# Handing x1 to the image layout by 96 row transfers inside SBUF instead of a store to DRAM and a load back

## The chip, the cores and the metric

The kernel runs on the 8 cores of one Trainium2 chip. All cores run one program, and a core's role (window attention, or attention over pooled keys) is read from an input and picks the branches. The metric is device time in microseconds of the slowest core. Most executions agree within some 0.3 to 0.5%.

## The reference, cut to what matters

```
x = x + L0(group_norm(x))            # x: (2, 384, 96, 96) float32
x = x + L1(group_norm(x), offset)    # this x, after layer 0, is called x1 in the kernel
# L0: half of the heads attend in 2x2 windows, half attend from all 9216 pixels to 2304 pooled keys;
#     each half is projected and has a bias added, and the halves are joined along the channels
# L1: channels in positions of 8; each position is shifted by its rounded offset (zeros outside),
#     then a 5x5 depthwise kernel made of the offset's remainder; separable, so two 96x96 matrices do both
```

Each core ends with 96 of the 384 channels of one batch element: it projects its heads' output into these channels, adds x, normalises by groups of 12 channels and convolves.

## The kernel before, in words

The end of the program, which the change touches, has two stages, each a block of its own with one instruction stream for each engine. A block ends with a drain and a meeting of all five engines (line 1238 in the trace for the block of the projection), so no engine starts the next stage before the last one has issued everything in this one.

**Projection** (`output_projection`). Channels lie on 96 partitions, pixels along them, in six chunks `c` of 1536 pixels, which are 16 image rows of 96. SyncE issues the loads of `xb` (the core's own x, L1272) and of `att_late` (attention output, L1263) in turn, then the load of `taps` (the matrices of the convolution, L1276), all on its one queue. ScalarE splits the attention output into a high half (L1289), GpSimd and VectorE make the low half (L1310, L1339), TensorE multiplies (L1327), ScalarE takes the product out of PSUM (L1302), VectorE adds it into `xb` (L1352, four additions per chunk) and gathers statistics (L1357, L1359). After the four additions of a chunk SyncE stores that chunk as x1 to DRAM (L1280): six stores of 96 runs of 6144 bytes.

**Convolution** (`displaced_convolution`). Image rows lie on 96 partitions: `xc[y, n, c, x]` with four pieces `n` of 24 channels. SyncE loads two small constants (L1410, L1411), waits for the six stores, then loads `xc` piece by piece (L1414, L1416); each load reads 2304 runs of 384 bytes. Meanwhile VectorE, with a matmul of TensorE and a root of ScalarE between, turns the statistics into a mean and a scale for each group (L1513 to L1532). VectorE normalises piece `n` into `xcn` (L1501, `normalise`), after a wait for that piece. TensorE makes for each of 12 positions 16 products (eight channels, two matrices, L1442 and L1453), with a copy by ScalarE between; VectorE adds `xc` to the result (L1509) and SyncE stores it (L1420, L1425).

The order of the work is written out by hand; semaphores carry the dependences.

Of the kernel before, what the change touches and what calls it, by code (L numbers as in the profile page):

```python
# [1218 lines left out]
                    step(TILES - 1)  # L1219


def output_projection(nc, roles, x_mine, att_dram, att_early, w_out_sb, bias, xb, x1_saved, x1_dram, x1_stats, taps_dram, taps, taps_in):

    f32, f16 = mybir.dt.float32, mybir.dt.float16
    ALU, ACT = mybir.AluOpType, mybir.ActivationFunctionType
    HD = att_dram.shape[0]
    CHUNKS, TOK = xb.shape[1], xb.shape[2]
    M = w_out_sb.shape[2]
    EARLY = att_early.shape[1]
    LANES, IMW, WN, STAT = 96, 96, 4, 512  # L1230
# [7 lines left out]
    with ExitStack() as ctx:  # L1238
# [8 lines left out]
        y = sb("y", [M, YR, WIN])  # L1247
# [12 lines left out]
        @block.sync  # L1260
        def _(sp):
            def load(c):
                sp.dma_start(att(c), att_dram[:, c * TOK:(c + 1) * TOK].rearrange("(t p) n -> p t n", p=LANES)).then_inc(att_in[c], 16)  # L1263

            with sp.If(roles["sync"] == HIGH):  # L1265
                for c in range(EARLY):
                    load(c)
            with sp.If(roles["sync"] == LOW):
                for c in range(EARLY):
                    sp.sem_inc(att_in[c], 16)  # L1270
            for c in range(CHUNKS):
                sp.dma_start(xb[:, c, :], x_mine[:, c * TOK:(c + 1) * TOK]).then_inc(x_in[c], 16)  # L1272
                if c + EARLY < CHUNKS:
                    load(c + EARLY)

            sp.dma_start(taps[:, :, :, :], taps_dram).then_inc(taps_in, 16)  # L1276
            for c in range(CHUNKS):

                sp.wait_ge(added, WN * (c + 1))
                sp.dma_start(x1_dram[:, c * TOK:(c + 1) * TOK], xb[:, c, :]).then_inc(x1_saved, 16)  # L1280

        @block.scalar
        def _(act):
# [75 lines left out]
            nc.vector.bn_aggr(x1_stats[:, :], stats[:, :])  # L1359


def displaced_convolution(nc, x1_dram, x1_saved, x1_saves, to_groups, eye, x1_stats, taps, taps_in, out):


    f32 = mybir.dt.float32
    ALU, ACT = mybir.AluOpType, mybir.ActivationFunctionType
    EPS = 1e-5
    C = x1_dram.shape[0]
    S, P = taps.shape[0], taps.shape[2]
    NG = to_groups.shape[1]  # L1370
    CP, CGRP = C // P, C // NG
    CH = 24
    POS, GRP = CH // CP, CH // CGRP
    N = C // CH
    BC = CP // 2

    with ExitStack() as ctx:
        def sb(name, shape):
            return ctx.enter_context(nc.sbuf_tensor(name, shape, f32))

        def sem(name):
            return ctx.enter_context(nc.semaphore(name))

        xc = sb("xc", [S, N, CH, S])
        xn = sb("xcn", [S, 2, CH, S])
        mid = sb("mid", [S, 2, CP, S])
        res = sb("res", [S, N, CH, S])
# [8 lines left out]
        diag = sb("diag", [NG, 2, NG])  # L1396
        mid_ps = ctx.enter_context(nc.psum_tensor("mid_ps", [128, 2, 2, 512], f32))
        out_ps = ctx.enter_context(nc.psum_tensor("conv_ps", [128, 2, 2, 512], f32))
        c_in, c_norm, first_done, mid_done = [sem(f"c_in{n}") for n in range(N)], sem("c_norm"), sem("first_done"), sem("mid_done")
        second_done, res_done, c_out = sem("second_done"), sem("res_done"), sem("c_out")  # L1400
        const_in, step, to_act, from_act = sem("t_in"), sem("t_step"), sem("t_to_act"), sem("t_from_act")
        to_pe, from_pe = sem("t_to_pe"), sem("t_from_pe")
# [2 lines left out]
        def image(t, n):  # L1405
            return t[n * CH:(n + 1) * CH].rearrange("c (y x) -> y c x", y=S)

        @block.sync
        def _(sp):
            sp.dma_start(to_g[:, :], to_groups).then_inc(const_in, 16)  # L1410
            sp.dma_start(eye_sb[:, :], eye).then_inc(const_in, 16)  # L1411

            sp.wait_ge(x1_saved, 16 * x1_saves)
            sp.dma_start(xc[:, 0, :, :], image(x1_dram, 0)).then_inc(c_in[0], 16)  # L1414
            for n in range(1, N):
                sp.dma_start(xc[:, n, :, :], image(x1_dram, n)).then_inc(c_in[n], 16)  # L1416
            for n in range(N - 1):

                sp.wait_ge(res_done, POS * (n + 1))
                sp.dma_start(image(out, n), res[:, n, :, :]).then_inc(c_out, 16)  # L1420
            for j in range(POS):

                sp.wait_ge(res_done, POS * (N - 1) + j + 1)
                span = slice(j * CP, (j + 1) * CP)
                sp.dma_start(image(out, N - 1)[:, span, :], res[:, N - 1, span, :]).then_inc(c_out, 16)  # L1425

            sp.wait_ge(c_out, 16 * (N - 1 + POS))
# [55 lines left out]
        @block.vector  # L1483
        def _(dve):
            v = nc.vector
            count = [0]

            def link(ins):

                count[0] += 1  # L1490
                ins.then_inc(step, 1)
                dve.wait_ge(step, count[0])

            def normalise(n):
                dve.wait_ge(c_in[n], 16)
                if n >= 2:

                    dve.wait_ge(first_done, POS * (n - 1))
                for g in range(GRP):
                    mean, rstd = (conv_norm[:, k, n * GRP + g:n * GRP + g + 1] for k in range(2))  # L1500
                    v.tensor_scalar(xn[:, n % 2, g * CGRP:(g + 1) * CGRP, :], xc[:, n, g * CGRP:(g + 1) * CGRP, :],  # L1501
                                    mean, rstd, ALU.subtract, ALU.mult).then_inc(c_norm, 1)

            def finish(n):
                for j in range(POS):
                    m = POS * n + j
                    dve.wait_ge(second_done, m + 1)
                    span = slice(j * CP, (j + 1) * CP)
                    v.tensor_tensor(res[:, n, span, :].rearrange("s (h c) t -> s h (c t)", h=2), out_ps[0:S, m % 2, :, 0:BC * S],  # L1509
                                    xc[:, n, span, :].rearrange("s (h c) t -> s h (c t)", h=2), ALU.add).then_inc(res_done, 1)  # L1510

            dve.wait_ge(const_in, 32)
            link(v.memset(ones[:, :], 1.0))  # L1513
            link(v.tensor_tensor(square[:, :], x1_stats[:, 0:1], x1_stats[:, 0:1], ALU.mult))
            link(v.tensor_copy(mean_sq[:, 0:1], x1_stats[:, 0:1]))
            v.tensor_tensor(mean_sq[:, 1:2], x1_stats[:, 1:2], square[:, :], ALU.add).then_inc(to_pe, 1)
            dve.wait_ge(from_pe, 1)
            link(v.tensor_copy(group[:, :], mid_ps[0:NG, 0, 0, 0:2]))
            link(v.tensor_tensor(newton[:, :], group[:, 0:1], group[:, 0:1], ALU.mult))
            link(v.tensor_tensor(group[:, 1:2], group[:, 1:2], newton[:, :], ALU.subtract))  # L1520
            v.tensor_scalar(group[:, 1:2], group[:, 1:2], EPS, None, ALU.add).then_inc(to_act, 1)
            dve.wait_ge(from_act, 1)
            link(v.reciprocal(root[:, :], root[:, :]))

            link(v.tensor_tensor(newton[:, :], root[:, :], root[:, :], ALU.mult))
            link(v.tensor_tensor(newton[:, :], newton[:, :], group[:, 1:2], ALU.mult))
            link(v.tensor_scalar(newton[:, :], newton[:, :], -0.5, 1.5, ALU.mult, ALU.add))
            link(v.tensor_tensor(group[:, 1:2], root[:, :], newton[:, :], ALU.mult))
            link(v.tensor_scalar(diag[:, 0, :], eye_sb[:, :], group[:, 0:1], None, ALU.mult))
            v.tensor_scalar(diag[:, 1, :], eye_sb[:, :], group[:, 1:2], None, ALU.mult).then_inc(to_pe, 1)  # L1530
            dve.wait_ge(from_pe, 2)
            link(v.tensor_copy(conv_norm[:, :, :], mid_ps[0:S, 0, 1, 0:2 * NG].rearrange("p (k g) -> p k g", k=2)))  # L1532
            normalise(0)
            for n in range(N):
                if n + 1 < N:
                    normalise(n + 1)
                finish(n)


def displaced_attention_kernel(nc, x, x_mine, role, w_in, w_out, b_out, offset, to_groups, from_groups, to_groups_mine,  # L1540
# [8 lines left out]
    def scratch(name, shape, dt):  # L1549
        return nc.dram_tensor(name, shape, dt, kind="Internal").ap()  # L1550
# [3 lines left out]
    v_dram = scratch("v_rows", [H, 128, KEYS // 128 * D], f32)  # L1554
    m_dram = scratch("maxima", [H * PIX // 1536, 1536 // 128, 2, 4, 32], f16)
    att_dram = scratch("attention_out", [H * D, PIX], f32)
    x1_dram = scratch("x1", [MINE, PIX], f32)
    taps_dram = scratch("taps_stored", [SIZE, 2, P, SIZE], f32)

    with ExitStack() as ctx:  # L1560
# [10 lines left out]
            window_attention(nc, roles, x, x_ring, wh, wl, identity, mean_rstd, att_dram)  # L1571
            low_projections(nc, roles, x, x_ring, wh, wl, mean_rstd, q_dram, k_dram, v_dram)
        xb = ctx.enter_context(nc.sbuf_tensor("xb", [MINE, PIX // CHUNK, CHUNK], f32))
        x1_saved = ctx.enter_context(nc.semaphore("x1_saved"))
        taps = ctx.enter_context(nc.sbuf_tensor("taps", [SIZE, 2, P, SIZE], f32))
        taps_in = ctx.enter_context(nc.semaphore("taps_in"))
        with ExitStack() as handed_on:
            att_early = handed_on.enter_context(nc.sbuf_tensor("att_early", [MINE, 2, H * D // MINE, CHUNK], f32))
            global_attention(nc, roles, q_dram, k_dram, v_dram, m_dram, att_dram, att_early)
            output_projection(nc, roles, x_mine, att_dram, att_early, w_out_sb, bias, xb, x1_saved, x1_dram, x1_stats, taps_dram, taps, taps_in)  # L1580
        displaced_convolution(nc, x1_dram, x1_saved, PIX // CHUNK, to_groups_mine, identity[0:NG, 0:NG], x1_stats, taps, taps_in, out)


# [50 lines left out]
```

## Time and profile before

| | us |
|---|---|
| median of 3 runs | 1852.31 (1845.68 to 1853.72) |
| the profiled execution, device time | 1845.93 |
| its span on core 4, the slowest | 1844.1 |
| spans of cores 0, 2, 4, 6 (pooled keys) | 1841.6, 1842.2, 1844.1, 1841.8 |
| spans of cores 1, 3, 5, 7 (windows) | 578.6, 577.9, 577.9, 578.0 |

The time is set by the even cores. Their projection and convolution take the last 101 us of the span, from 1743 us on; what stands before is not touched by the change. Times in rows are microseconds from the span's start; names are the program's names of tiles, with `x` standing for the DRAM tensor of x1 too.

### The profile page before, as it was taken

What the parts mean: (1) busy time and instruction counts of PE and PEld (TensorE: products, weight loads), DVE (VectorE), ACT (ScalarE), POOL (GpSimd) and SP (SyncE); (2) the same over time, 40 slices, a digit from 0 to 9 for tenths busy, and PEclk for the clock granted to TensorE, in tenths of its full rate; (3) what the DMA queues carried; (4) which work ended last, traced back from release to release, by engine and by line L of the source; (5) the groups of instructions that cost most, each with busy time, mean ns of one, the idle gap of its engine ahead of it and who ended that gap; (6) DMA issues with size and microseconds to landing.
All of it is one profiled execution on the core that took longest, in us unless ns stands there. A gap on an engine that the chain in (4) does not pass through costs nothing. (4 is left out here: it accounts for less than half of the span.)

```text
span 1844.1 us, 27816 instructions; the slowest of 8 cores (577.9 to 1844.1 us)
## 1 busy us (share of the span) xinstructions
PE 1641.7 (89%) x10762; PEld 623.9 (34%) x10762; DVE 1443.4 (78%) x1546; ACT 1177.7 (64%) x2196; POOL 1396.5 (76%) x678
## 2 busy tenths in 40 slices
PE   0287689999999999999999999999999999998467
PEld 0154413333333333333333333333333333332147
DVE  7777587888888888888888888888888888881184
ACT  1244306677777777777777777777777777767452
POOL 3244205889898999989999989999998999889530
PEclk9999859999999999999999999999999999999878
DMA  9654307899999999999999999999999999999587
GB/s 295 211 156 152 100 20 148 169 182 193 193 191 199 197 191 193 192 195 198 196 187 194 197 201 195 191 185 192 205 197 193 189 191 187 203 195 197 114 236 154
DMA packets 110309, 339.94 MB, mean 184 GB/s; under 512 B 48602, under 2 KB 55546, under 8 KB 108922
## 3 DMA queue, kind: packets, MB, share of 16 engines
q0 software_dynamic: 46224, 252.47, 70.3%
q1 hardware_dynamic: 63722, 84.74, 15.9%
q8 instruction: 87, 1.43, 0.3%
q10 hardware_dynamic: 224, 0.88, 0.1%
q14 instruction: 52, 0.43, 0.1%
HBM read 59.72 MB, written 25.88 MB: 46 GB/s over the span
## 5 line engine op out<-in xcount | busy, mean ns | idle before, releaser
L1181 DVE TENSOR_REDUCE part_max<-max_ps 128x1 f32<-128x1024 f32 (+1 forms) x972 | 1132.8, 1217 | 228.9 <-PE max_ps L992 225.9
L1065 ACT ACTIVATE probs<-score_ps 128x512 f32<-128x512 f32 x1944 | 1027.4, 607 | 383.0 <-PE score_ps L1005 298.4
L1122 POOL TENSOR_TENSOR prob_sum<-prob_sum,probs 128x1536 f32<-128x1536 f32 x249 | 979.7, 3934 | 5.0 <-DMA probs<-probs 4.6
L1005 PE MATMUL score_ps<-q_ring,k_ring 98*128 98x512 f16 x1944 | 639.8, 382 | 14.1 <-DMA q_ring<-maxima 6.2
L992 PE MATMUL max_ps<-k_ring,q_ring 96*128 96x512 f16 (+1 forms) x2160 | 599.6, 368 | 25.6 <-DMA q_ring<-q_parts 10.4
L1107 POOL DMA_DIRECT2D probs<-probs x321 | 376.3, 1177 | 179.1 <-PE out_ps L1016 154.5
L1016 PE MATMUL out_ps<-probs,v_ring 128*32 128x384 f32 x5184 | 486.3, 493 | 8.1 <-ACT out_sb L1072 8.1
L1005 PEld LDWEIGHTS score_ps<-q_ring,k_ring 98*128 98x128 f16 x1944 | 187.0, 97 | 460.2 <-ACT probs L1065 268.7
L992 PEld LDWEIGHTS max_ps<-k_ring,q_ring 96*128 96x128 f16 x2160 | 183.7, 98 | 266.0 <-DVE part_max L1181 137.4
L1016 PEld LDWEIGHTS out_ps<-probs,v_ring 128*32 128x32 f32 x5184 | 138.3, 109 | 267.8 <-issue 140.5
L1122 POOL TENSOR_TENSOR prob_sum<-probs 128x1536 f32<-128x1536 f32 x36 | 132.2, 3672 | 22.0 <-issue 22.0
L715 POOL TENSOR_TENSOR lxl<-lxn,lxh 128x1536 f16<-128x1536 f32 x18 | 58.0, 3236 | 81.6 <-ACT lxh L691 81.6
L648 PE MATMUL lring_ps<-lxh,wh 128*96 128x512 f16 x108 | 45.8, 424 | 42.8 <-issue 23.3
L1080 ACT ACTIVATE sum_sb<-score_ps 128x384 f32<-128x384 f32 x36 | 17.6, 490 | 62.3 <-PE score_ps L1028 62.3
L1156 DVE STREAM_TRANSPOSE sum_t<-sum_sb 128x384 f32<-128x384 f32 x36 | 20.5, 568 | 46.7 <-ACT sum_sb L1080 46.7
L1130 POOL TENSOR_TENSOR o_norm<-out_sb,recip 128x384 f32<-128x384 f32 x36 | 48.5, 1349 | 8.2 <-DVE recip L1167 8.2
L246 PE MATMUL g_ps<-mean_sq,to_g 128*32 128x2 f32 x6 | 0.5, 192 | 58.3 <-DVE mean_sq L201 58.3
L691 ACT CAST lxh<-lxn 128x1536 f16<-128x1536 f32 x18 | 26.3, 1468 | 31.5 <-DVE lxn L264 31.5
L648 PE MATMUL lring_ps<-lxl,wh 128*96 128x512 f16 x108 | 45.2, 418 | 0.0
L648 PE MATMUL lring_ps<-lxh,wl 128*96 128x512 f16 x108 | 45.1, 418 | 0.0
L264 DVE TENSOR_SCALAR lxn<-x_ring,mean_rstd 128x768 f32<-128x768 f32 x36 | 39.2, 1135 | 6.5 <-PEq L291 6.5
L762 DVE SCALAR_TENSOR_TENSOR q_st<-lring_ps,q_st 96x512 f16<-96x512 f32 x36 | 24.5, 683 | 20.9 <-ACT q_st L677 20.9
(138 smaller groups left out, 766.9 us busy)
## 6 DMA issues: line engine op xcount, KB each, us to landing
probs<-probs POOLq DMA_DIRECT2D x321, 768.0 KB, 7.8
pieces<-x SPq DMA_DIRECT2D x9, 1536.0 KB, 20.8
x_ring<-x SPq DMA_DIRECT2D x18, 768.0 KB, 7.3
q_ring<-q_parts SPq DMA_DIRECT2D x108, 96.0 KB, 6.3
q_parts<-q_st SPq DMA_DIRECT2D x24, 288.0 KB, 3.1
attention_out<-o_norm SPq DMA_DIRECT2D x36, 192.0 KB
att_late<-attention_out SPq DMA_DIRECT2D x4, 1152.0 KB, 19.3
xb<-x_mine SPq DMA_DIRECT2D x6, 576.0 KB, 21.5
```

The source lines that it names most:

```text
L264: last = nc.vector.tensor_scalar(dst[:, dy], src[:, dy], mean_rstd[:, ct, 0:1], mean_rstd[:, ct, 1:2], ALU.subtract, ALU.mult)
L648: last = nc.tensor.matmul(ring_ps[0:M, bank, 0:width], (wh, wl)[a][:, ct, col + mt * M:col + (mt + 1) * M], moving, start=m == 0, stop=m = ...
L691: nc.scalar.copy(xh[:, s % 2, ct, :], xn[:, ct, :]).then_inc(xh_done, 1)
L715: nc.gpsimd.tensor_tensor(xl[:, s % 2, ct, :], xn[:, ct, :], xh[:, s % 2, ct, :], ALU.subtract).then_inc(xl_done, 1)
L992: last = nc.tensor.matmul(max_ps[:, g % MAX_SLOTS, to:to + n], q_ring[0:3 * D, t % SLOTS, qb * LANES:(qb + 1) * LANES], k_ring[0:3 * D, t ...
L1005: nc.tensor.matmul(score_ps[:, n % SCORE_BANKS, :], k_ring[0:3 * D + 2, t // CHUNKS % 2, kb * LANES:(kb + 1) * LANES], q_ring[0:3 * D + 2, ...
L1016: last = nc.tensor.matmul(out_ps[quarter * D:(quarter + 1) * D, 0:QUARTER], v_ring[:, t // CHUNKS % 2, kb * D:(kb + 1) * D], slot(t, kb)[: ...
L1065: nc.scalar.activation(probs[:, kb % RING, at:at + BANK], score_ps[:, n % SCORE_BANKS, :], ACT.Exp, scale=SCALE).then_inc(drained, 1)
L1107: pool.dma_start(slot(t, 2 * pair), slot(t, 2 * pair + 1), accum_op=ALU.add).then_inc(paired[turn % 3], 16)
L1122: nc.gpsimd.tensor_tensor(whole, first, slot(t, 2 * pair), ALU.add).then_inc(adds_done, 1)
L1130: nc.gpsimd.tensor_tensor(o_norm[:, :], out_sb[:, t % 2, :], recip[:, :], ALU.mult).then_inc(o_ready, 1)
L1181: nc.vector.tensor_reduce(out, src, AX.X, ALU.max).then_inc(max_read, 1)
```

## The change

The store to DRAM and the load from it are gone. When a chunk's additions are done, SyncE issues 16 transfers, one for each image row `y`: the 96 runs of 384 bytes of that row, one from each channel's partition of `xb`, go to the one partition `y` of `xc`, where they fill 36,864 contiguous bytes. There are 96 such transfers in all, and all of them raise one semaphore, `rows_in`. `xc` is now allocated ahead of the projection. `normalise(0)` waits for all 96 rows; the waits of the later pieces are gone.

```diff
@@ output_projection, sync engine
                 sp.wait_ge(added, WN * (c + 1))
-                sp.dma_start(x1_dram[:, c * TOK:(c + 1) * TOK], xb[:, c, :]).then_inc(x1_saved, 16)
+                rows = TOK // IMW
+                for y in range(rows):
+                    sp.dma_start(xc[rows * c + y:rows * c + y + 1, :, :, :].rearrange("y n c x -> y (n c) x"),
+                                 xb[:, c, y * IMW:(y + 1) * IMW]).then_inc(rows_in, 16)
@@ displaced_convolution, allocation
-        xc = sb("xc", [S, N, CH, S])
@@ displaced_convolution, sync engine
-            sp.wait_ge(x1_saved, 16 * x1_saves)
-            sp.dma_start(xc[:, 0, :, :], image(x1_dram, 0)).then_inc(c_in[0], 16)
-            for n in range(1, N):
-                sp.dma_start(xc[:, n, :, :], image(x1_dram, n)).then_inc(c_in[n], 16)
@@ displaced_convolution, vector engine
             def normalise(n):
-                dve.wait_ge(c_in[n], 16)
+                if n == 0:
+                    dve.wait_ge(rows_in, 16 * row_loads)
@@ displaced_attention_kernel
-    x1_dram = scratch("x1", [MINE, PIX], f32)
-        x1_saved = ctx.enter_context(nc.semaphore("x1_saved"))
+        rows_in = ctx.enter_context(nc.semaphore("rows_in"))
-            output_projection(nc, roles, x_mine, att_dram, att_early, w_out_sb, bias, xb, x1_saved, x1_dram, x1_stats, taps_dram, taps, taps_in)
-        displaced_convolution(nc, x1_dram, x1_saved, PIX // CHUNK, to_groups_mine, identity[0:NG, 0:NG], x1_stats, taps, taps_in, out)
+            xc = handed_on.enter_context(nc.sbuf_tensor("xc", [SIZE, 4, MINE // 4, SIZE], f32))
+            output_projection(nc, roles, x_mine, att_dram, att_early, w_out_sb, bias, xb, rows_in, xc, x1_stats, taps_dram, taps, taps_in)
+            displaced_convolution(nc, xc, rows_in, SIZE, to_groups_mine, identity[0:NG, 0:NG], x1_stats, taps, taps_in, out)
```

## Rows read from the trace of the kernel before

**Rows 1.** The chain that ended last, from 1768 us: start, us, what.
```profile
1768.19 1.89 DVE xb L1352 x4
...
1775.71 1.89 DVE xb L1352 x4
...
1783.52 1.89 DVE xb L1352 x4
...
1791.08 1.88 DVE xb L1352 x4
...
1792.97 3.61 DMA x<-xb
...
1796.60 6.10 DMA xc<-x
...
1804.61 5.41 PE mid_ps L1442 x32
...
1840.02 0.95 DVE res L1509
```

**Rows 2.** VectorE in order of time, 1785 to 1845 us: start, us, instruction, idle before.
```profile
1794.89 0.64 DVE L1359 BATCH_NORM_AGGREGATE x_stats<-x_bn 96x2 f32<-96x108 f32 x1
1797.49 0.14 DVE L1513 MEMSET ones_g<- 8x96 f32 x1 [1.96 <-DMA eye_sb<-identity]
...
1801.41 0.17 DVE L1532 COPY conv_norm<-mid_ps 96x16 f32<-96x16 f32 x1 [0.59 <-PE mid_ps L1461]
1802.80 1.67 DVE L1501 TENSOR_SCALAR xcn<-xc,conv_norm 96x1152 f32<-96x1152 f32 x2 [1.22 <-DMA xc<-x]
```

**Rows 3.** SyncE's queue in order of time, 1640 to 1845 us: start, us of issue.
```profile
1743.21 0.35 SPq L1272 DMA_DIRECT2D xb<-x_mine  x1
...
1748.06 1.39 SPq L1276 DMA_DIRECT2D taps<-taps_stored  x1
1762.85 30.42 SPq L1280 DMA_DIRECT2D x<-xb  x6
1795.79 0.32 SPq L1410 DMA_DIRECT2D to_g<-to_groups_mine  x1
1796.15 0.32 SPq L1411 DMA_DIRECT2D eye_sb<-identity  x1
```

**Rows 4.** Meeting of the engines at the projection's end: SyncE's two instructions (line 1238).
```profile
L1238 SPq DRAIN  x1: 123/123/123, 1793.3 to 1793.3; - x1
...
L1238 SPq EVENT_SEMAPHORE  x1: 17/17/17, 1795.7 to 1795.7; - x1
```

**Rows 5.** Granted clock and DMA by stretch: us, busy (x) per engine, PEclk, DMA, GB/s.
```profile
1793.00:1797.50 4.50, 0.00 (x0) 0.00 (x0) 2.50 (x5) 1.28 (x1) 0.00 (x0) 0.50 0.45 132
1797.50:1814.00 16.50, 10.08 (x85) 9.91 (x86) 6.80 (x21) 2.58 (x4) 0.00 (x0) 0.62 1.16 215
1814.00:1844.10 30.10, 25.98 (x306) 25.82 (x304) 13.65 (x15) 7.15 (x9) 0.00 (x0) 1.00 0.46 119
```

**Rows 6.** DMA issues of the whole span: transfer, count, KB each, median us to landing.
```profile
taps<-taps_stored SPq DMA_DIRECT2D x1, 864.0 KB, 35.1
```

**Rows 7.** DMA packets: 1743–1749.45, 1762.85–1783.2, 1796.5–1798.88, 1798.88–1802.70, 1802.7–1806.6 us.
```profile
DMA packets 228, 1.30 MB, mean 202 GB/s; under 512 B 16, under 2 KB 16, under 8 KB 228
...
q1 hardware_dynamic: 916, 5.28, 101.1%
...
DMA packets 794, 0.26 MB, mean 109 GB/s; under 512 B 794, under 2 KB 794, under 8 KB 794
...
DMA packets 2457, 0.94 MB, mean 245 GB/s; under 512 B 2457, under 2 KB 2457, under 8 KB 2457
...
DMA packets 2344, 0.89 MB, mean 229 GB/s; under 512 B 2344, under 2 KB 2344, under 8 KB 2344
```

**Rows 8.** Core 1, tile xb: issue in ns, min/median/max, first and last start.
```profile
L1272 SPq DMA_DIRECT2D xb<-x_mine x6: 336/446/5670, 471.6 to 481.6; - x6
```

**Rows 9.** DMA queue, 1797.5 to 1814 us: packets, MB, share of 16 engines.
```profile
q1 hardware_dynamic: 9280, 3.54, 115.7%
```

**Rows 10.** First stage, 25 to 30 us by stretch (columns of rows 5); DMA packets 10–30 us.
```profile
25.00:30.00 5.00, 0.00 (x0) 0.00 (x0) 4.26 (x8) 1.16 (x1) 1.97 (x1) 1.00 0.99 350
...
DMA packets 642, 6.74 MB, mean 337 GB/s; under 512 B 75, under 2 KB 75, under 8 KB 105
```

More of the change, by code:

```diff
@@ L1219, in _, with output_projection @@
                     step(TILES - 1)
-def output_projection(nc, roles, x_mine, att_dram, att_early, w_out_sb, bias, xb, x1_saved, x1_dram, x1_stats, taps_dram, taps, taps_in):
+def output_projection(nc, roles, x_mine, att_dram, att_early, w_out_sb, bias, xb, rows_in, xc, x1_stats, taps_dram, taps, taps_in):
     f32, f16 = mybir.dt.float32, mybir.dt.float16
@@ L1359, in _, with displaced_convolution @@
             nc.vector.bn_aggr(x1_stats[:, :], stats[:, :])
-def displaced_convolution(nc, x1_dram, x1_saved, x1_saves, to_groups, eye, x1_stats, taps, taps_in, out):
+def displaced_convolution(nc, xc, rows_in, row_loads, to_groups, eye, x1_stats, taps, taps_in, out):
     f32 = mybir.dt.float32
@@ L1367, in displaced_convolution @@
     EPS = 1e-5
-    C = x1_dram.shape[0]
     S, P = taps.shape[0], taps.shape[2]
+    C = out.shape[0]
     NG = to_groups.shape[1]
@@ L1398, in displaced_convolution @@
         out_ps = ctx.enter_context(nc.psum_tensor("conv_ps", [128, 2, 2, 512], f32))
-        c_in, c_norm, first_done, mid_done = [sem(f"c_in{n}") for n in range(N)], sem("c_norm"), sem("first_done"), sem("mid_done")
+        c_norm, first_done, mid_done = sem("c_norm"), sem("first_done"), sem("mid_done")
         second_done, res_done, c_out = sem("second_done"), sem("res_done"), sem("c_out")
```

## The prediction

> **What bounds the end now.** I read the spans first: the even cores set the time, and only their last 101 us hold the change. Then the chain of waits of core 4. From 1768 us on it is VectorE's additions, chunk by chunk: chunks 1, 2, 3 and 5 are added at 1770.1, 1777.6, 1785.4 and 1793.0, the ends of four rows [rows 1]. Then come the last store of x1 (3.61 us), the load of the first piece of `xc` (6.10), one normalisation, and TensorE without a gap worth naming up to 1840.0, with the last addition behind it. So the round trip through DRAM stands on the chain with 9.7 us. The reader should ask what would be the chain if it were gone, and VectorE's own order of time answers: its last statistics end at 1795.53, the first instruction of the next stage starts at 1797.49, after the small constants, and the mean and scale are ready at 1801.58. The normalisation waits for `xc` from there to 1802.80, 1.2 us [rows 2]. So a free x1 is worth 1.2 us: 0.07%. What can be measured of this kernel begins at about 0.5%, 9.3 us.
>
> The third view is SyncE's queue, the place to which the change moves work [rows 3], with the meeting of the engines: SyncE is done with its stores at 1793.3 and stands there until 1795.7 for VectorE [rows 4]. Today SyncE is early at this meeting. The constants, and with them the statistics' chain, start only after it.
>
> **What goes.** Six stores and four loads, worth 1.2 us as worked out. The second piece's wait goes too, but TensorE has two earlier positions of work over it: it runs from 1804.61 through [rows 1], so that is nothing. From the start of the normalisation (1802.80) to the end of the span (1844.1) there are 41.3 us, which I leave as they are. TensorE's granted clock is 0.50, the lower level of 1.2 GHz, while it idles at 1793 to 1797.5, and 1.00, the upper of 2.4, from 1814 on [rows 5]; it would start from the same idle level after a longer wait, so the climb costs the same.
>
> **What is added: 96 issues on SyncE ahead of the meeting.** First, when can they be issued? SyncE's queue is full at that time. The load of `taps`, issued at 1748.06, lands 35.1 us later [rows 3, 6], at 1783.2, and rows issued behind it on the same queue stand behind it. In the kernel before this costs nothing, since three stores are only three instructions. How many rows does the queue take? Up to the end of the issue of `taps` (1749.45) SyncE asked for 6 x 96 + 4 x 192 + 96 = 1440 runs, and each transfer adds one small packet on each of 16 engines (the first stretch shows 16 small ones for the first one finished): 101 packets on each engine, of which 228 / 16 = 14 had run: 87 held. The loads of `xc` give the same: their second, third and fourth issues end at 1798.9, 1802.7 and 1806.6, when 794, 3251 and 5595 packets had run, 50, 203 and 350 for each engine, against 145, 290 and 435 asked for by the transfers ahead of them: 95, 87, 85 held [rows 7]. And on core 1, with two more loads on the queue, one issue of 0.45 us takes 5.67 [rows 8]. So SyncE is stopped when about 87 packets for each engine are waiting. A row brings 6 + 1 = 7, so the queue holds 12 rows. At 1762.85, when chunk 0 is added, 916 / 16 = 57 are still ahead [rows 7]: four rows go in, then SyncE stands, and at 1783.2 it has issued 12 rows of the 48 that are ready.
>
> Second, at what pace do the other 84 go? The trace has no transfer into one partition, so this is bounded. (a) The engines: 9280 packets of 384 bytes took 115.7% of 16 engines over 16.5 us [rows 9], 33 ns each; six of them 0.20 us per row. (b) The issue: 0.36 us from one to the next where the queue is empty (1795.79 to 1796.15), and ten issues from 1743.21 to 1748.06 with transfers in flight, 0.485 us each [rows 3]. (c) The partition: all 16 engines write one partition. The most that any one partition is seen to take is what one engine gives it: at 350 GB/s, 21.9 GB/s for each engine, in packets of 10.5 KB, rows of a single partition [rows 10]. If a partition takes no more than that, a row of 36,864 bytes costs 1.69 us. The ends are 0.36 and 1.69. I take 0.485: it is the same queue, with transfers in flight, and with 12 rows waiting the engines need not all stand at the same partition, so that several can be written at a time. I give the upper end a chance of its own below.
>
> **Sum.** 84 x 0.485 = 40.7 us after 1783.2: SyncE is done at 1823.9 instead of 1793.3, past VectorE. Now the whole stage waits for SyncE: from VectorE's 1795.53 the first constant's issue came 0.26 us later, and from that to mean and scale it was 5.8 [rows 2, 3]; so the normalisation starts at 1823.9 + 6.1 = 1830.0. The last rows land meanwhile. That is 27.2 us later than 1802.80, and nothing behind gives it back. `normalise(0)` waiting for all rows costs nothing more; behind it VectorE has only the convolution's own work. GpSimd has none there. The profiled execution would take 1845.93 + 27.2 = 1873.1. The median of the runs shown stands 6.4 above that execution, so for a median I say 1879, 1.5% slower.
>
> **The rivals.** *One partition at a time* (chance 0.12, with all above 1.04 us per row). The engines stay together and each row takes 1.69 us: 96 rows from 1783.2 to 1945.4, the constants queued behind them, then 4.1 us for mean and scale [rows 2]: 146.7 us later, 1999. For it: all 16 engines have their six packets of a row before those of the next. Against it: nothing binds them to one another but the fill of the queue.
> The Trainium skill, SBUF — State Buffer, section Door 1: The DMA port swizzle, groups partitions on 16 ports and gives 27.6 GB/s for partitions 0 to 3 on one port, which speaks against this change; by that a row is 1.34 us, and the time an estimated 1965. No row here shows two engines on one port.
>
> *The half of it* (0.17): two partitions' worth of such a rate, 0.84 us a row (0.6 to 1.04 as a band): 84 rows take 70.6, 57.1 us later, 1909.
>
> *The queue doesn't stop SyncE* (0.18, 0.08 of it slower). The rows of chunks 0 to 2 all go in, and only the pace counts. At 0.36 the last 48 rows run from 1785.4 to 1802.7, the normalisation starts at 1808.8, 6.0 later: 1858, which is within 0.5%. At 0.485 all 96 run without a gap from 1762.85 to 1809.4: 12.7 later, 1865. Against it stand three full queues.
>
> *Not slower.* The above at a pace that keeps up. For SyncE to be done by 1804.8, the bound of 0.5%, the last 48 rows need 0.40 us or less, in a queue that takes them; then the time lies at 1851 (the 1.2 us gained) to 1861. Issue spacings of 0.36 speak for it, the full queue against. 0.10 to be within the bound, out of the 0.18. Faster by more would need more than the 1.2 us that lie there, and no row has them: 0.03.
>
> **Chances.** Forecast (queue stops, 0.36 to 0.6 us a row, 1869 to 1889): 0.50. With 0.17, 0.12, 0.08, 0.10 and 0.03 they make 1. The range leaves out the serial partition and the lower tail: from 1858 (empty queue, 0.36) to 1926 (1.04 us a row). Faster 0.03, within 0.5% 0.10, slower 0.87.
>
> **What would show it.** In the profile after: issues of rows stretched or missing between 1763 and 1783, about 12 rows issued by 1783; from there a steady spacing, which is the disputed number; SyncE last at the meeting, VectorE idle from 1795.5 on; 5.8 us from the first constant to mean and scale; 41 us of convolution as before. It goes wrong if the spacing after 1783 is a multiple of 0.485 (the partition), if 48 rows are issued by 1785 (the queue), or if the last rows land long after the meeting, so that the normalisation waits for them.

## The result: 3.4% slower, and the profile after

The changed kernel takes a median of 1915.05 us over six executions, the kernel before 1853.01. Executions disturbed by a lower granted clock on one die are left out of every ratio and rate here. The ratio is 1.0344, 95% interval 1.0304 to 1.0385: some 63 us. The profiled execution takes 1916.25 us (span 1914.5, core 2), 70.3 more than that of before. The forecast was 27.2 more, a median of 1879. The range (1858 to 1926) holds the time only because it takes in the rival of 0.84 us a row; the forecast's own band was 1869 to 1889.

The chain that ended last in the changed kernel (start, us, what), against [rows 1]:

```profile
1855.57 0.33 SPq L1412
...
1855.94 12.68 DMA eye_sb<-identity
...
1872.81 1.68 DVE xcn L1500 x2
...
1874.62 5.40 PE mid_ps L1440 x32
...
1910.31 0.95 DVE res L1508
```

There is no `x<-xb` and no `xc<-x` any more. In their place stands a load of 8 x 8 numbers that takes 12.68 us to land; before, VectorE had that constant 1.34 us after its issue began [rows 2, 3]. The reader should ask what lies in front of it. VectorE in order of time shows how long the core waits, against [rows 2]:

```profile
1793.99 0.64 DVE L1362 BATCH_NORM_AGGREGATE x_stats<-x_bn 96x2 f32<-96x108 f32 x1
1868.68 0.14 DVE L1512 MEMSET ones_g<- 8x96 f32 x1 [74.05 <-DMA eye_sb<-identity]
...
1872.61 0.17 DVE L1531 COPY conv_norm<-mid_ps 96x16 f32<-96x16 f32 x1 [0.59 <-PE mid_ps L1459]
1872.81 3.24 DVE L1500 TENSOR_SCALAR xcn<-xc,conv_norm 96x1152 f32<-96x1152 f32 x4
```

The projection ends when it did (1794.6 against 1795.5), mean and scale take 4.1 us from the constant on as before, and from the normalisation to the end of the span there are 41.7 us instead of 41.3. All of the loss lies in the 74.05 us between. SyncE's queue and the meeting of the engines, against [rows 3, 4], and the transfers' landing:

```profile
1762.06 92.84 SPq L1282 DMA_DIRECT2D xc<-xb  x96
1855.57 0.33 SPq L1412 DMA_DIRECT2D to_g<-to_groups_mine  x1
```
```profile
L1238 DVEq DRAIN  x1: 654/654/654, 1794.0 to 1794.0; - x1
L1238 SPq DRAIN  x1: 368/368/368, 1855.0 to 1855.0; - x1
```
```profile
L1282 SPq DMA_DIRECT2D xc<-xb x96: 591/686/5457, 1762.1 to 1853.8; - x96
...
DMA to landing us min/median/max: 14.3/18.8/26.0
```

SyncE is done at 1854.9, 60 us after VectorE. Each row lands 14 to 26 us after its issue: the rows wait for one another in the queue. So it isn't the issue that sets the pace but what comes behind it. The packets say how slow that is: their sum in 1800 to 1850 us, and their rate in 1790 to 1800 us (bins of 0.25 us), against [rows 9]:

```profile
DMA packets 6368, 2.10 MB, mean 42 GB/s; under 512 B 6368, under 2 KB 6368, under 8 KB 6368
...
q1 hardware_dynamic: 6368, 2.10, 132.9%
```
```profile
GB/s 32 32 34 35 29 49 42 51 63 63 60 34 35 31 32 32 34 35 29 49 42 52 55 63 63 26 32 42 26 34 34 40 28 40 42 63 48 68 60 31
```

At 42 GB/s the 36,864 bytes of a row take 0.88 us. A packet takes 1.329 x 50 x 16 / 6368 = 167 ns on the mean, with the small ones counted that each transfer adds (2.10 MB over 6368 packets are 330 bytes each, not 384); a share above 100% means that an engine has more than one in flight. The packets of the loads before took 33. And the rate has a pattern: some 2 us at about 32, a climb to 63, and again, with about 14 bins from climb to climb, 3.5 us. Four rows take 4 x 0.88 = 3.5 us. The pattern repeats every four rows, that is, every four partitions.

### The profile page after: what moved, and what is told of

Read it like the earlier page. It is cut to its first block and busy times, and to the rows that moved or that the text cites. A ratio compares the mean times of both kernels' runs of the same rounds, so it can differ in the third digit from the quotient of the medians.

```text
span 1914.5 us, 27900 instructions; the slowest of 8 cores (633.4 to 1914.5 us)
## 1 busy us (share of the span) xinstructions
PE 1640.6 (86%) x10762; PEld 623.3 (33%) x10762; DVE 1446.2 (76%) x1546; ACT 1178.0 (62%) x2196; POOL 1396.1 (73%) x678
```

## The experiments

My first theory was the forecast's: SyncE's issue sets the pace (C below). The trace after contradicts it, and two are left that the pattern of four can tell: a limit that neighbouring partitions share (A), or a price of each packet or of one partition by itself (B). Edits are against the changed kernel unless said otherwise, times are device time of the profiled execution.

**The order of the rows within a chunk** (`e1_four_groups`, `e2_two_groups`).

```diff
-                for y in range(rows):
+                for y in [4 * g + i for i in range(4) for g in range(4)]:                          # e1
+                for y in [8 * h + 4 * g + i for h in range(2) for i in range(4) for g in range(2)]: # e2
```

> Rows of a chunk issued in the order 0, 4, 8, 12, 1, 5, ...: neighbours in the queue lie four partitions apart. Theory A (four neighbouring partitions share a write limit, and the 16 engines, which go through the rows in one order, mostly stand at one group of four): the rate from 1785 us on rises from the 42 GB/s of the changed kernel to what SyncE issues, 0.64 us per row, 57 GB/s; the last row lands some 15 to 25 us earlier and the time falls from 1916 to 1890 to 1900. Theory B (a row's price is that of its 384-byte packets, or of one partition alone, and order is nothing): 42 GB/s, 0.87 us per row, 1916 as before. Theory C (SyncE's issue alone, 0.64 us per row): 42 GB/s would have to be explained by issue, so order is nothing: 1916.

> Order 0, 4, 1, 5, 2, 6, 3, 7, 8, 12, ...: two groups of four partitions in turn. Theory A: between the changed kernel and the order over four groups, 0.64 to 0.75 us per row, 49 to 57 GB/s. Theories B and C: 0.87 us per row, 42 GB/s, as in the changed kernel.

Measured for e1: ratio to before 1.0215 (1.0176 to 1.0254), 1892.0 us profiled. Rows' issues and landings of the whole span, then packets at 1800 to 1830 us:

```profile
L1282 SPq DMA_DIRECT2D xc<-xb x96: 591/595/3362, 1768.1 to 1838.8; - x96
...
DMA to landing us min/median/max: 4.5/5.3/20.5
```
```profile
DMA packets 5280, 1.74 MB, mean 58 GB/s; under 512 B 5280, under 2 KB 5280, under 8 KB 5280
...
q1 hardware_dynamic: 5280, 1.74, 43.6%
```

The same transfers, in another order, go at SyncE's pace (0.64 us each, 48 of them in 30 us), land after 5.3 us instead of 18.8, and a packet takes 40 ns instead of 167. e2 gives the same: 58 GB/s in these 30 us, 1891.0 in one execution. Order matters, so a price of the packet or of one partition by itself (B) falls, and issue alone (C) can't be what the changed kernel waits for. Theory A is left.

**The shape of the destination** (`e4_flat`).

```diff
-  ....rearrange("y n c x -> y (n c) x")
+  ....rearrange("y n c x -> y (n c x)")
```

> The same rows in the same order, but the destination is written as one run of 9216 elements in place of 96 runs of 96. If the shape of the destination makes the issue dear (0.595 us where the queue has room, against 0.30 for the old store), the shortest issue falls to 0.30 to 0.36 us. The pace of the rows: theories A and B say 0.87 us as before, since the engines' packets are the same; theory C says it falls with the issue.

Issue 591 ns at the least, 0.84 us per row, 44 GB/s, 1907.5 us: nothing changes. The issue's 0.59 us is not a matter of how the run is written.

**The same transfers into DRAM** (`e9_rows_to_dram`, built on the kernel before; the edit shortened, the loads of `xc` then read 9216-byte runs).

```diff
-  sp.dma_start(x1_dram[:, c * TOK:(c + 1) * TOK], xb[:, c, :])
+  for y in range(rows):
+      sp.dma_start(x1_dram[rows * c + y:rows * c + y + 1, :].rearrange("y (n x) -> y n x", x=IMW),
+                   xb[:, c, y * IMW:(y + 1) * IMW])        # x1_dram now [SIZE, MINE * SIZE]
```

> The same 96 rows in the natural order, 384-byte runs out of xb, but each into a contiguous row of DRAM; xc is then loaded from there in four loads of 9216-byte runs. A limit of partition groups on the writing side can't act: the rows go at SyncE's pace, at 0.62 us each if the issue's price comes from the 96 short runs, at 0.36 if it comes from the destination in one partition; SyncE is done at 1835 or at about 1813. If the price of a row lies in reading 384-byte runs from xb (B), 42 GB/s and 0.87 us stay and SyncE is done at about 1855.

Measured 1869.2 us, 22 over the median of the kernel before on that chip (1847.1). Rows at 1790 to 1815 us:

```profile
L1282 SPq DMA_DIRECT2D x<-xb x55: 424/426/428, 1789.6 to 1814.9; - x55
...
DMA to landing us min/median/max: 1.6/1.6/1.6
```
```profile
DMA packets 5967, 1.97 MB, mean 79 GB/s; under 512 B 5967, under 2 KB 5967, under 8 KB 5967
...
q1 hardware_dynamic: 5967, 1.97, 31.4%
```

In the natural order, out of the same 384-byte runs of `xb`, a row goes every 0.47 us (36,864 bytes at 79 GB/s), lands after 1.6, and a packet takes 21 ns. So neither the reading nor the number of transfers is at fault: the writing into SBUF, row by row into neighbouring partitions, is. The pace itself was not foreseen: the expectation had 0.62 or 0.36. The issue is 0.43 us here and 0.59 with a destination in SBUF; that much goes with the destination.

**Which partitions share the limit.** To compare orders alone, these five issue all rows after the last addition, when the queue is empty; only the order differs (edit in short form, `order` as in the table).

```diff
-            for c in range(CHUNKS):
-                sp.wait_ge(added, WN * (c + 1))
-                for y in range(rows):
+            sp.wait_ge(added, WN * CHUNKS)
+            for row in order:        # c, y = row // 16, row % 16
```

> All rows after the last addition, into an empty queue, in the order 0, 1, 2, ...: the control of the order 0 to 3, 32 to 35, 64 to 67, ... with 30 GB/s and 1.2 us per row. If the limit is one of partition groups (A, in the form where 32 apart share it), this order has four rows in turn at one group and runs at 42 GB/s, 0.87 us per row, as in the changed kernel; the last row lands about 84 us after 1797 and the time is 1925 to 1935. If the late start or the deeper queue made the 30 GB/s, it is 30 GB/s here too and the time is 1968.

> All 96 rows are issued after the last addition (about 1793 us), when the queue is empty, in the order 0 to 3, 32 to 35, 64 to 67, 4 to 7, 36 to 39, ... Theory A with groups of four neighbours only: the pace is that of the changed kernel, 0.87 us per row. Theory A in the wider form, where partitions 32 apart share the same limit too (eight rows in turn at one): 1.0 to 1.3 us per row. Theory B: 0.87. In each case the time is later than the changed kernel's, as the rows start at 1793: 96 x 0.87 = 83.5 us, last row at about 1877, some 8 us later than 1868.6.

> Late start, empty queue, order 0, 32, 1, 33, 2, 34, ... and then 64 to 95. If partitions 32 apart share the limit: 30 to 31 GB/s all along, as with 0, 1, 2, ... If the groups are of four neighbours alone: two groups in turn, so as much as the order 0, 4, 1, 5, ... has in the first 64 rows, clearly over 31 GB/s.

> Late start, empty queue, order 0, 4, 1, 5, 2, 6, 3, 7, 8, 12, ...: two groups of four in turn. The control of the order with 32 between: 38 to 49 GB/s if groups of four neighbours are what counts, between the natural order's 31 and the 49 of eight groups in turn. If the late start alone holds it down: 31 GB/s.

> All rows after the last addition, in the order 0, 4, 8, ..., 28, 1, 5, ...: eight neighbours in the queue lie in eight groups. If only groups and SyncE's issue set the pace: 0.62 us per row, 59 GB/s, each row landing in under 5 us, the last some 61 us after the first issue; time 1895 to 1905. If the rows' packets have a limit of their own below that, the landing times grow along the queue.

| run | order | GB/s, 1820 to 1850 us | us per row | time, us |
|---|---|---|---|---|
| e7_late_natural | 0, 1, 2, 3, 4, ... | 31 | 1.19 | 1957.7 |
| e6_late_pairs | 0-3, 32-35, 64-67, 4-7, ... | 29 | 1.27 | 1967.9 |
| e12_pairs_32 | 0, 32, 1, 33, 2, ... | 29 | 1.27 | 1961.9 |
| e13_pairs_4 | 0, 4, 1, 5, 2, 6, ... | 50 | 0.74 | 1911.9 |
| e5_late_spread | 0, 4, 8, ..., 28, 1, 5, ... | 49 | 0.75 | 1915.3 |

The times per row are 36,864 bytes by the rate. The two pairs side by side, e12 first (columns of rows 5):

```profile
1820.00:1850.00 30.00, 0.00 (x0) 0.00 (x0) 0.00 (x0) 0.00 (x0) 0.00 (x0) 0.50 1.39 29
```
```profile
1820.00:1850.00 30.00, 0.00 (x0) 0.00 (x0) 0.00 (x0) 0.00 (x0) 0.00 (x0) 0.50 1.29 50
```

Two neighbours in the queue that lie 4 partitions apart go at 50 GB/s, two that lie 32 apart at 29, as slow as 0, 1, 2. So a group of four neighbours and the four that lie 32 further on, as 0 to 3 and 32 to 35, share one limit; from an empty queue it is 29 to 31 GB/s for all 16 engines together. The Trainium skill, SBUF — State Buffer, section Door 1: The DMA port swizzle, names just this group as one port and gives 27.6 GB/s for partitions 0 to 3. The runs agree in the group and show 29 to 31 GB/s; why a few GB/s more, no view shows.

The limit is there from the first row, though the packets hide it at first. In e12, whose first 64 rows go to such pairs, the first nine rows and the packets' rate over the first 4 us are:

```profile
L1281 SPq DMA_DIRECT2D xc<-xb x9: 590/595/632, 1790.5 to 1795.6; - x9
...
DMA to landing us min/median/max: 4.8/9.1/12.6
```
```profile
1791.75:1795.75 4.00, 0.00 (x0) 0.00 (x0) 1.26 (x3) 0.00 (x0) 0.00 (x0) 0.50 0.33 61
```

The packets run at 61 GB/s, near SyncE's pace, but the first row lands at 1795.3 and the ninth at 1808.2: 1.6 us from one to the next. In e13 the same nine land 0.86 us apart. So in the first microseconds of a backlog the packets' rate doesn't show the limit, and the landings do.

e12 and e13 came within 1 GB/s of what was expected; three expectations missed. e7 was to run at 42 GB/s if groups alone set the pace; its 31 is what it had for the late start, which the next experiment takes up. e6 alone would not have told the two forms of the theory apart: four rows in turn at a group are slow with either, and its 29 stands beside 31 for e7; its 0.87 us for groups of four neighbours missed. e5 was to go at SyncE's 0.62 us with every row landing in under 5 us. It took 0.75, and the landings grew from 3.5 to 17.3 us, as they did in e13 (3.6 to 17.1). So from an empty queue there is a further limit, which changing the group at every row doesn't lift; no run tells what it is.

**Why 31 GB/s here and 42 in the changed kernel** (`e10_wait_taps`, `e11_taps_ahead`).

```diff
+            sp.wait_ge(taps_in, 16)                          # e10, ahead of the loop over chunks
```
```diff
             sp.wait_ge(added, WN * CHUNKS)                   # e11, on e7
+            sp.dma_start(taps[:, :, :, :], taps_dram).then_inc(taps_in, 16)   # moved here
```

> The changed kernel's order and chunks, but SyncE waits until the taps have landed (1783 us) before the first row, so that rows never stand behind other loads in the queue. If the backlog set the engines apart (each comes to the rows at another moment) and that is why the changed kernel runs at 42 GB/s and not at the 31 of the late start: 30 to 32 GB/s here, the last row lands 96 x 1.2 = 115 us after 1783, the time is 1940 to 1950. If what makes the difference is the late start itself: 42 GB/s, 0.87 us per row, last row at 1867, time as the changed kernel's, 1910 to 1920.

> The late start in the natural order (31 GB/s), with the load of the taps moved to stand right ahead of the first row in the queue. If a load ahead sets the engines apart: 38 to 44 GB/s, and the time falls from 1958 to 1925 to 1935 in spite of 4 us more ahead of the rows. If not: 31 GB/s, and the time is 1958 to 1962.

e10: 31 GB/s, 1949.8 us. e11: 36 GB/s, 1943.7 us. Packets of e10 and then e11 at 1820 to 1850 us:

```profile
DMA packets 2803, 0.92 MB, mean 31 GB/s; under 512 B 2803, under 2 KB 2803, under 8 KB 2803
```
```profile
DMA packets 3229, 1.07 MB, mean 36 GB/s; under 512 B 3229, under 2 KB 3229, under 8 KB 3229
```

The profile is of the slowest core. The four that set the time show more (GB/s, 1820 to 1840 us):

| run | loads right ahead | core 0 | core 2 | core 4 | core 6 |
|---|---|---|---|---|---|
| changed kernel | eleven | 50 | 42 | 47 | 47 |
| e11_taps_ahead | one | 41 | 35 | 41 | 43 |
| e10_wait_taps | none | 31 | 31 | 31 | 31 |
| e7_late_natural | none | 31 | 31 | 31 | 30 |

So the loads ahead of the rows in the queue, which I had counted as a cost, help: rows that start into an empty queue keep to the 31 of one group on every core, whether they start at 1784 or at 1791. Behind one load three of the cores lie in the 38 to 44 expected, and the slowest, which sets the time, at 35. Behind loads the cores of one execution differ by 8 GB/s, so that the step from one load to eleven, 35 to 43 against 42 to 50, is less sure than that from none to one. This fits engines that come to the rows at different moments and so stand at two groups for part of the time, but which engine wrote where isn't to be seen in the views, so the mechanism is argued and not shown.

**Two queues** (`e8_two_queues`): order of e1, ScalarE issues 36 of the 96.

```diff
+            first = (rows, rows, rows, 12, 0, 0)[c]
+            return order[first:] if queue else order[:first]   # SyncE, then ScalarE after its last product
```

> Order over four groups; SyncE issues chunks 0 to 2 and twelve rows of chunk 3, ScalarE the other 36 after its last product is out of PSUM. If the issue of one queue (0.62 us per row) is what is left once the groups are spread: both end at about 1813 us on the scale of the kernel before instead of 1835, and the time is 1865 to 1875. If the rows' data path is the limit at 59 GB/s: no change against the one queue with that order, 1890. If two queues meet at the same groups: between the two.

Ratio to before 1.0167 (1.0100 to 1.0234), which e1's interval overlaps. Rows of the profiled execution, and its rate with both queues at work:

```profile
L1268 SPq DMA_DIRECT2D xc<-xb x60: 591/602/3043, 1765.4 to 1815.4; - x60
L1268 ACTq DMA_DIRECT2D xc<-xb x36: 607/617/1617, 1791.1 to 1818.7; - x36
...
DMA to landing us min/median/max: 5.0/16.6/25.0
```
```profile
1795.00:1812.00 17.00, 0.00 (x0) 0.00 (x0) 2.30 (x4) 0.00 (x0) 0.00 (x0) 0.50 1.39 58
```

Two queues issue twice as fast, and the rows land 16.6 us after issue instead of 5.3, at the same 58 GB/s. So the theory that one queue's issue is all that is left falls. Whether the data path ends there or the two queues met at the same groups, which the expectation named too, this run doesn't tell.

No version beats the kernel before, and by the reading of [rows 2] none could by much: there a free x1 would give 1.2 us.

## Why the prediction was wrong, step by step

- **What a free x1 is worth, and the meeting.** The meeting came as said: SyncE was last (1855.0 against 1794.0), and VectorE stood idle from its own end on. That a free x1 is worth 1.2 us at most, no run tests.
- **The full queue stops SyncE.** Right in kind: the longest issue is 5457 ns, in the first 26 us. The count was short. In 1762 to 1782.5 us (issues, KB each, median us to landing)

```profile
xc<-xb SPq DMA_DIRECT2D x18, 36.0 KB, 22.5
```

  18 rows were issued, not 12, and later a landing of 18.8 us at 0.88 us per row means 21 in the queue, 34 us at 1.19 in e7 means 28. This erred against the change, by a few microseconds.
- **The pace, 0.485 us per row: the step that failed.** It was 0.88. The bounds (0.36 and 1.69) held, and the choice between them did not. I took the price of an issue with transfers in flight and argued that with a dozen rows waiting several partitions can be written at a time. What counts first is the group and not the partition: neighbours in the queue's order lie in one group and share its limit, 31 GB/s from an empty queue and 42 in the changed kernel. e9 shows how good the price was for what it was: with DRAM as the destination a row takes 0.47, and the time is 22 us over before, where 27.2 was forecast. Even spread over groups, rows into SBUF take 0.64, at SyncE's pace.
- **"The last rows land meanwhile": also wrong.** With a queue that is behind, the constants issued after the meeting stand behind some twenty rows: 12.68 us instead of 1.34. I had said so for the rival of one partition at a time and not for the forecast. The rows themselves were late too: the last two land 14.4 us after their issue,

```profile
L1282 SPq DMA_DIRECT2D xc<-xb x2: 1010/1042/1075, 1852.8 to 1853.8; - x2
...
DMA to landing us min/median/max: 14.3/14.4/14.4
```

  so at 1868.2; the forecast had the normalisation start 6.1 us after SyncE is done, which is 1861.0 here.
- **The sum.** SyncE done at 1854.9 instead of 1823.9: 31.0. The constants: 11.3. With the 27.2 of the forecast 69.5, of the 70.3 measured. The rest is the convolution's 0.4 and the meeting: from SyncE's last issue to that of the constants it took 0.67 us, where 0.26 was put.
- **The rivals.** "The half of it", 0.84 us a row and 1909 us, had 0.17 and came closest, but by luck: its reason was two partitions at the rate of one engine each, and no run shows that. One partition at a time (1.69 us) was too dear, since the limit of a group is above what one engine was seen to give; its form, one row after the other, is nearest in e7 and e10, at 1.19. In "not slower", 1804.8 as the latest end for SyncE counts from the end of mean and scale, 1801.58; by the terms of the sum, from 1802.80, it is 1806.0. Nothing hangs on it.

## What to carry to other kernels

Before a transfer is cut into rows that each go to one partition, ask which partitions all engines then write at a time: rows of 36 KB that went one after the other into partitions of one group of four (with the four 32 further on) got 29 to 31 GB/s here from an empty queue. If it must be done, issue the rows so that neighbours lie in different groups; here that alone took 1.3 points off 3.4. And whatever is issued on the same queue after such a backlog, however small, waits for it, as the constants did for 12.68 us. They could go ahead, which no run tries; an estimate from this trace is a gain of 4.6 us, not of 11.3, as the last rows land at 1868.2 and the normalisation, which needs them, starts at 1872.81.

## What the runs showed that was not expected

- Loads ahead in the same queue made the rows faster: 42 to 50 GB/s by core behind eleven loads, 35 to 43 behind one, 30 to 31 on every core behind none.
- Eight groups in turn (49 GB/s) from an empty queue were no faster than two (50), while two or four in turn behind the loads reached the 58 that SyncE issues.
- An issue takes 0.59 us with a destination in one partition of SBUF, 0.43 with a row of DRAM, with the same source; writing the destination as one run doesn't change it.
